# One state earlier: the preparation of the next chunk in a state-space stage

## The diff under test

Nearly all steps of the next chunk's front move one state earlier, on each engine: on TensorE the transposition, the projections and the convolution (and the out-projection of the chunk before); on ScalarE all steps; on VectorE `clip` and the `finish` of the chunk before; on GpSimd both splits and `excess`. `less`, `deltas` and `inputs` stay where they were, so that `excess`, `less` and `inputs` on GpSimd, two of them behind one state until now, stand behind states 12, 13 and 14. `norms` keeps its place ahead of state 0. No arithmetic changes.

```diff
@@ tensor
-                table = {1: [(False, turn)],
-                         2: [(False, lambda c, q: project(c, q, (0, 1)))],
-                         3: [(False, lambda c, q: project(c, q, (2, 3)))],
-                         4: [(False, sres_free), (True, lambda c, q: project_out(c, q, (0, 1)))],
-                         5: [(True, lambda c, q: project_out(c, q, (2, 3))), conv((1, 0))],
-                         6: [conv((1, 1), (1, 2))], 7: [conv((1, 3), (0, 0))], 8: [conv((0, 1), (0, 2))],
-                         9: [conv((0, 3))], 10: [(False, project_x)], 11: [(False, project_dt)]}
+                table = {0: [(False, turn)],
+                         1: [(False, lambda c, q: project(c, q, (0, 1)))],
+                         2: [(False, lambda c, q: project(c, q, (2, 3)))],
+                         3: [(False, sres_free), (True, lambda c, q: project_out(c, q, (0, 1)))],
+                         4: [(True, lambda c, q: project_out(c, q, (2, 3))), conv((1, 0))],
+                         5: [conv((1, 1), (1, 2))], 6: [conv((1, 3), (0, 0))], 7: [conv((0, 1), (0, 2))],
+                         8: [conv((0, 3))], 9: [(False, project_x)], 10: [(False, project_dt)]}
@@ scalar
-                front = ((1, evacuate), (2, x_in), (3, res), (9, x_conv), (10, d_raw), (11, split), (12, exponential),
-                         (13, logarithm))
+                front = ((0, evacuate), (1, x_in), (2, res), (8, x_conv), (9, d_raw), (10, split), (11, exponential),
+                         (12, logarithm))
@@ vector
-                front = ((11, clip), (14, deltas))
+                front = ((10, clip), (14, deltas))
...
-                table[5] = [(True, finish)]
+                table[4] = [(True, finish)]
@@ gpsimd
-                front = ((10, split1), (11, split2), (13, excess), (13, less), (14, inputs))
+                front = ((9, split1), (10, split2), (12, excess), (13, less), (14, inputs))
```

## What the kernel has to compute

```python
xr = x @ in_proj_w + in_proj_b
x_in, res = (xr[..., :D_INNER], xr[..., D_INNER:])
xp = jnp.pad(x_in, ((0, 0), (D_CONV - 1, 0), (0, 0)))
xc = conv_b + sum((xp[:, k:k + l, :] * conv_w[k] for k in range(D_CONV)))
xc = jax.nn.silu(xc)
proj = xc @ x_proj_w + x_proj_b
d_raw, Bm, Cm = jnp.split(proj, 3, axis=-1)
delta = jax.nn.softplus(d_raw @ dt_proj_w + dt_proj_b)
A = -jnp.exp(A_log)
dA = jnp.exp(delta[..., None] * A)
dBx = (delta * xc)[..., None] * Bm[:, :, None, :]
...
h = dA_t * h + dBx_t
y = jnp.einsum('bdn,bn->bd', h, c_t)
...
y = ys.transpose(1, 0, 2) + xc * D_skip
return y * jax.nn.silu(res) @ out_proj_w + out_proj_b
```

## The kernel as it stood

| | before |
|---|---|
| device time, median of 3 runs | 1965.59 us (1963.13 to 1968.12) |
| profiled execution: its time | 1963.5 us |
| profiled execution: its span | 1961.7 us |
| instructions | 55959 |
| TensorE (PE) busy | 1626.6 us, 83% |
| VectorE (DVE) busy | 1290.5 us, 66% |
| ScalarE (ACT) busy | 977.0 us, 50% |
| GpSimd (POOL) busy | 811.4 us, 41% |
| products u x B row, L1395 (first and last start) | 442.3 to 970.7 us |

### Profiler output for the unedited kernel

One profiled execution on the slowest core, in us unless ns is written; L12 is line 12 of the kernel. 1 busy time (PEld: TensorE's weight loads), 2 busy tenths in 40 slices (PEclk: granted clock), 3 DMA queues, 4 the chain that ended last, 5 costly groups with the idle time before them and its releaser, 6 DMA issues.

```text
span 1961.7 us, 55959 instructions
## 1 busy us (share of the span) xinstructions
PE 1626.6 (83%) x20443; PEld 1085.4 (55%) x20475; DVE 1290.5 (66%) x2784; ACT 977.0 (50%) x2260; POOL 811.4 (41%) x557
## 2 busy tenths in 40 slices
PE   4999997668778877987755899299999789998595
PEld 3777775433333333432245889266766556666585
DVE  5666665849889988989873444555555556666533
ACT  2555556567677676766323566133433333332363
POOL 0111113636787787777646755011111023221563
PEclk9999998889889989989957999699999989997798
DMA  5000030000000000000012322300000300000224
GB/s 140 15 16 16 13 108 1 1 1 1 1 1 1 1 0 1 0 0 1 0 39 66 92 59 57 99 16 16 13 13 20 95 2 0 0 0 7 69 73 117
DMA packets 91586, 57.26 MB, mean 29 GB/s; under 512 B 15880, under 2 KB 85379, under 8 KB 91456
## 3 DMA queue, kind: packets, MB, share of 16 engines
q1 hardware_dynamic: 80128, 40.87, 8.0%
q0 software_dynamic: 7168, 12.71, 2.0%
q10 hardware_dynamic: 4160, 2.10, 0.4%
HBM read 38.71 MB, written 19.01 MB: 29 GB/s over the span
## 4 chain that ended last, share of the span: by engine, by line
PE 63%; issue 9%; DVE 8%; POOL 6%; POOLq 5%; ACT 3%; DMA 3%; DVEq 2%; ACTq 0%; SPq 0%
PE PS L494 7%; PE PS L1215 6%; PE PS L1666 5%; PE PS L1655 5%; PE PS L531 4%; PE PS L499 4%; PE PS L538 3%; PE PS L521 3%; PE PS L1161 2%; PE PS L452 2%; PE PS L548 2%; POOL hC L1480 2%; PE PS L395 2%; PE PS L472 2%; POOL rows_by_expert L1926 2%
## 5 line engine op out<-in xcount | busy, mean ns | idle before, releaser
L843 POOL TENSOR_TENSOR qexp<-qT,mask 128x512 f32<-128x512 f32 (+1 forms) x96 | 127.3, 1326 | 717.2 <-DVE qT L640 457.2
L1480 POOL TENSOR_TENSOR hC<-hs,Cb 128x1024 f32<-128x1024 f32 x128 | 301.8, 2358 | 131.9 <-DVE hs L1402 80.0
L1402 DVE TENSOR_TENSOR_SCAN hs<-dA,PS 128x512 f32<-128x512 f32 x256 | 297.4, 1203 | 1.8 <-POOL hC L1480 1.8
L1215 PE MATMUL PS<-hC,ident 128*128 128x512 f32 x512 | 265.1, 643 | 10.8 <-POOL hC L1480 7.9
L652 DVE TENSOR_REDUCE negm<-PS 128x8 bf16<-128x1024 f32 (+1 forms) x160 | 194.9, 1218 | 55.2 <-PE PS L452 51.2
L803 ACT ACTIVATE pT<-PS 128x512 f32<-128x512 f32 x192 | 107.4, 595 | 163.0 <-PE PS L499 102.9
L1313 ACT ACTIVATE dA<-delta,Aneg 128x504 f32<-128x504 f32 x256 | 167.9, 705 | 28.0 <-DVE delta L1360 27.6
L1395 DVE TENSOR_TENSOR PS<-u,PS 128x512 f32<-128x512 f32 x256 | 163.5, 684 | 13.2 <-PE PS L1227 6.7
L1215 PEld LDWEIGHTS PS<-hC,ident 128*128 128x128 f32 x512 | 102.6, 206 | 121.5 <-issue 100.5
L1666 PE MATMUL PS<-E_W,hT 128*128 x1024 | 139.9, 280 | 11.8 <-issue 9.5
L494 PE MATMUL PS<-qexp,kT 32*128 32x256 f32 x1024 | 145.0, 400 | 3.8 <-ACT pT L800 1.6
(11 more groups left out here) (281 smaller groups left out, 3338.4 us busy)
## 6 DMA issues: line engine op xcount, KB each, us to landing
xin<-rows_by_expert SPq DMA_DIRECT2D x128, 65.0 KB
ctxb<-in_ctx SPq DMA_DIRECT2D x64, 128.0 KB, 2.1
E_W<-in_ffn_W SPq DMA_DIRECT2D x32, 256.0 KB, 5.4
yb<-rows_by_token_U SPq DMA_DIRECT2D x16, 256.0 KB, 4.7
rows_by_expert<-zrows SPq DMA_DIRECT2D x32, 65.0 KB
X<-in_x ACTq DMA_DIRECT2D x4, 512.0 KB, 6.7
yb<-rows_by_token_V SPq DMA_DIRECT2D x8, 256.0 KB, 3.9
out<-X SPq DMA_DIRECT2D x8, 256.0 KB, 4.0
```

The source lines that it names most:

```text
L843: nc.gpsimd.tensor_tensor(qexp[:, p, 0:QN].rearrange("p (b h q) -> p b h q", b=BPT, h=HG), qT[:, p, :].rearrange("p (b q) -> p b q", b=BPT ...
L1215: last = nc.tensor.matmul(PS[:, B_Y[m], :], ident[:], hC[:, n % NX, m, :], start=n == 0, stop=n == DSTATE - 1)
L1402: nc.vector.tensor_tensor_scan(hs[:, n % NH, m, :], dA[:, n % NA, m, :, :].rearrange("p b q -> p (b q)"), PS[:, B_X + m, :], 0.0, ALU.mult ...
L1480: nc.gpsimd.tensor_tensor(hC[:, n % NX, :, :], hs[:, n % NH, :, :], Cb[:, n % 2, :].unsqueeze(1).to_broadcast([P, HALVES, CHUNK]), ALU.mul ...
```

## Measured

The edit cost 2.9% of the run time.

The changed kernel takes 2024.1 us (median of 4 runs, 2020.2 to 2028.6) against 1966.9 us of the kernel before on the same chip: a ratio of 1.0288, 95% interval 1.0258 to 1.0318. It is 57 us slower.

A forecast was written before the change was run, and what follows sets the result against it. VectorE was taken to set the pace; each chunk loses 6.0 - 1.3 - 1.1 = 3.6 us, and six chunks plus 2 us for the first make about 24 us. Forecast 1989 us, 1976 to 2000 in 8 of 10 cases.

The forecast's parts named there:

- The transposition ahead of state 0's add-up: On TensorE at the chunk's start: waiting for the normalisation delays state 1's B row, 6.0 us of new VectorE idling per chunk.
- The smaller gate wait: On VectorE behind state 1: the gate's wait for TensorE falls from 2.04 to 0.7 us, 1.3 us won per chunk.
- The gain at the deltas: On VectorE ahead of the deltas: excess fills GpSimd's idle time before state 13's product, so they come about 1.06 us earlier.
- The first chunk: First chunk of the stage: it has no add-up to hold, so it loses only about 2 us.
- The last chunk: Last chunk of the stage: it loses nothing.
- The other steps that move have slack there: Remaining moved steps of the chunk's front: they have slack where they stand; no size was given.
- The rival that the forecast named: At state 1 VectorE's slack hides the transposition; only 1.06 us of seven chunks remain, 1958 us; faster by over 0.3%: 0.06.

## Looking back

### Why the prediction was right in direction and too small

The kernel became slower because VectorE idles at two new places of a chunk, and the main cause is the one that the forecast lacked: ScalarE's step res (the SiLU that makes the gate's factor sres), moved from behind state 3 to behind state 2, has to wait 3.8 us a chunk for a buffer that GpSimd has not yet read. It holds up the C row and the out-projection on TensorE, and VectorE idles 4.6 to 6.3 us ahead of state 4. With a third buffer for sres and every step where the change had put it, the changed kernel took 1985.1 us instead of 2024.1 us, and a chunk 71.0 instead of 77.2 us (68.3 before the change); with res, the out-projection and finish put back, it took 1991.0 us and a chunk 71.9 us. So this part is 5.3 to 6.2 us of the 8.9 us that a chunk lost. The other part is the transposition at state 0, 3.2 us a chunk when it is moved alone. That is a net price: the idling that it brings ahead of state 1, 5.0 us a chunk on average in the changed kernel, is nearly as long as the 5.7 us ahead of state 4, but with the transposition alone moved the gate behind state 1 no longer idles, 1.4 us a chunk before. With the normalisation done one chunk earlier, which takes away that idling and the gate's too, the changed kernel took 1987.6 us and a chunk 71.3 us. The measured time lies outside the range that was given, 1976 to 2000 us.

- **The transposition ahead of state 0's add-up: right in kind, about half again too large.** The prediction said that TensorE would wait there for the normalisation and give out state 1's B row 6.0 us late. The changed kernel shows 5.87 us in one chunk and 3.0 to 6.1 us over the chunks. With the transposition alone moved, the kernel took 1986.7 us against 1964.9 us before, 3.2 us a chunk, where the forecast's terms for this move were 6.0 - 1.3 = 4.7 us. The forecast was read from one chunk and applied to all; in every second chunk VectorE itself loses about 2 us ahead of state 0's product and scan, and the transposition is that much less late (4.0 us of idling in such a chunk, 5.9 us in the others).
- **The smaller gate wait: right in the chunk read, too large on average.** It was to fall from 2.04 to 0.7 us; it stands at 0.7 us in the chunk read. But in every second chunk of the kernel before the gate waited 0.3 to 0.4 us only, so over five chunks the average fell from 1.4 to 0.4 us, 1.0 instead of 1.3 us.
- **The gain at the deltas: right in kind, too large.** 1.06 us was claimed, as excess was to fill the time that GpSimd idled ahead of state 13's product; the wait fell from 3.91 to 3.13 us, 0.8 us. State 13's product on GpSimd did not follow right behind excess: it waited 0.65 and 0.81 us, in two chunks read, for its C row from ScalarE. With only the steps from the x-projection on moved (and the convolution packed tighter to make room), the kernel took 1965.3 us against 1964.9 us, ratio 0.9987 to 1.0026: the gain is lost in what it brings with it.
- **The first chunk: wrong by little.** It was to lose about 2 us; between its u and the next it took 63.9 us before and 63.8 us after.
- **The last chunk: wrong by little.** It was to lose nothing; from its u to the last addition to X it took 3.7 us longer. VectorE waited 0.86 and 1.24 us ahead of the products of states 3 and 4, where it had not waited before, and the last out-projection took 3.45 instead of 2.05 us, at a granted clock of 0.56 instead of 1.00. Why the clock was lower there, behind a wait of 3.06 us in both kernels, is not shown.
- **"The other steps that move have slack there": this is the step that failed.** No number was given for it, and it put these moves at nothing. That VectorE hardly idles there says nothing on how early a step could start. For res the code names two conditions: its in-projection, and that the gating of the chunk two back has read the buffer. In the chunk read after the change that gating ended at 757.22 us, while the copy of state 2's C row, which stands ahead of res on ScalarE, had ended at 753.48 us; with a third buffer res began 0.3 us behind that copy. Before the change the gating had ended only 0.5 us ahead of res, and a state takes VectorE 3.4 us. The gating itself sits behind state 1 on GpSimd and behind the gate on VectorE, so moving res ahead by a state moved it ahead of its own releaser. This was worth 5.3 to 6.2 us a chunk, 32 to 37 us over six chunks, more than the whole forecast loss of 24 us.
- **The rival that the forecast named** (VectorE's slack hides the transposition, 1958 us) did not occur.

How the wait got from ScalarE to VectorE was settled by taking the links away one by one. With the out-projection and its wait for res put back to state 4, but res left early, the kernel stayed at 2026.1 us: the idling moved from state 4 to state 5, because state 3's C row was now the one that came late from ScalarE. With res put back as well it took 1991.0 us. An engine's stream is in order, so what stands behind a waiting step waits too. The Trainium skill's page "PSUM — Partial Sum Buffer" (section "Engine vs sequencer instructions") says so of ScalarE, VectorE and GpSimd, calling their queues strictly first in, first out. The traces agree: in the 3.84 us ahead of res, ScalarE did nothing, though the next decay could have run: the scan of state 0, which frees its buffer, had ended at 742.40 us.

The Trainium skill's page "Perfetto Trace Analysis" (section "Optimization Strategy") says that the same gap repeating on the engine that should be saturated can mean too few buffers. The traces agree: on VectorE, which sets the pace here, a gap of 4.6 to 6.3 us ahead of state 4 repeats in six chunks of the changed kernel, behind a wait of res for its buffer of 3.8 us each, and with a third buffer both are gone.

### What to carry to other kernels

Before a step is moved ahead in a software pipeline, list every semaphore it waits on, the one that frees its output buffer too, and look up when each releaser ends; a step with slack behind it need not have slack ahead of it. Where a chunk's front and the end of the chunk before last share two buffers, the step that writes can't be moved past the step that reads, and a third buffer is what buys the move. A step that has to wait belongs behind the work of its own engine that others wait for, and when one such wait is removed, look where its engine's other outputs go: they may carry the same delay by another way.

### What the runs showed of the hardware

TensorE's granted clock was low behind its wait for the normalisation, in one chunk of the changed kernel read closely. In the busy time by stretch of the changed kernel the granted clock is the third number from the end: first the stretch with the 5.82 us wait for the normalisation, then the transposition, add-up and B and C rows behind it, then the states that follow:

```profile
737.00:743.20 6.20, 0.39 (x1) 0.10 (x1) 5.05 (x6) 1.69 (x3) 5.99 (x4) 0.66 0.00 0
743.30:748.90 5.60, 5.60 (x11) 2.87 (x12) 0.64 (x2) 2.01 (x4) 1.02 (x1) 0.50 0.00 0
749.00:759.00 10.00, 7.71 (x20) 3.05 (x18) 9.34 (x12) 5.14 (x8) 7.52 (x4) 0.99 0.00 0
```

The granted clock was 0.50 (its 1.2 GHz level) right behind the idle stretch and 0.99 (2.4 GHz) in the busy one that followed; the add-up of four matmuls took 3.62 us in the first and 1.88 us in the second, so of the 5.87 us that VectorE waited ahead of state 1 in this chunk about 1.7 us are the slower add-up. The slow add-up itself is not new: before the change the one behind the transposition took 3.62 us too, but state 1's B row stood ahead of it. The Trainium skill's page "TensorE: Matmul & The Clock Gate" (Part 1, "What's actually happening") says that the clock has these two levels only; the two stretches agree with it.

A table load on ScalarE took 1.28 us, and the SiLU behind it began 0.01 us after the load's end (757.32 + 1.28 against 758.61). Two such loads stand around res, 2.56 of the 3.87 us from the start of res to the next decay (757.32 to 761.19), and are part of the delay that a late res passes on.
